# A recommendation model on one NeuronCore: the table scan is taken out, and the last field's rows of 14 tiles are copied one by one through SyncE's and ScalarE's queues

## The chip, the cores and the metric

The kernel runs on one core of a Trainium2 chip. The metric is the device time of one execution in microseconds, as the median of the runs. The engines are named TensorE (PE, and PEld for its weight loads), VectorE (DVE), ScalarE (ACT), GpSimd (POOL) and SyncE (SP). SyncE computes nothing; it issues transfers. TensorE's granted clock is given as a share of 2.4 GHz, and its two levels are 1.2 and 2.4 GHz.

## What is computed

For 2,048 samples, a row of 64 floats is looked up for the user, one for the item, and one in each of 26 sparse tables. The 28 rows side by side (1,792 floats) go through a layer of 128 units with relu and through an output unit with a sigmoid. Row numbers beyond a table are put to its last row.

```python
ue = user_emb[user_ids]
ie = item_emb[item_ids]
se = jax.vmap(lambda t, idx: t[idx], in_axes=(0, 1), out_axes=1)(sparse_tables, sparse_features)
se = se.reshape(se.shape[0], -1)
concat = jnp.concatenate([ue, ie, se], axis=-1)     # 2048 x 1792
h = jax.nn.relu(concat @ W1 + b1)                   # 1792 -> 128
raw = h @ W2 + b2
return jax.nn.sigmoid(raw)
```

The user and item tables have 125,000 rows, each sparse table 12,500.

## The kernel before

The 2,048 samples are 16 tiles of 128, one sample to a partition. A step is two tiles (`SLOTS`), so there are eight steps. A tile's features are 28 columns of 64 floats, which make 14 chunks of 128 features.

**Gathers.** GpSimd fetches a column of a tile with one indirect transfer (line 216): 128 row numbers, one a partition, bring 128 rows of 256 bytes. Its program is nothing but these, in the order of tiles and columns. The two first steps gather all 28 columns of each tile. In the six other steps the last two fields are left out in the first tile, and the last but one in the second: three columns a step, 18 in all, are fetched in another way.

**The scan.** These 18 come out of the two last tables, which are loaded whole (40 transfers of SyncE's queue, lines 195 and 196), split by ScalarE and VectorE into three bfloat16 parts (lines 369 to 372, 305 to 309), and held in SBUF, 100 rows to a partition. For each step VectorE makes 100 masks (line 276), one for each row of a partition's hundred, and TensorE multiplies them with the tables' parts (line 446), so that the wanted rows add up in `picked_ps`. ScalarE moves them (line 390), and they go into the layer's sum through line 472.

**The layer.** The columns of a tile are handled in groups of four chunks, four, four, and one or two single ones. TensorE turns the chunks of a group (`turn`, line 417), ScalarE moves the result to SBUF (`move`, line 357), and TensorE multiplies it by W1 (`multiply`, line 431). VectorE does relu and the product with W2 (line 245). A last activation (line 402) and a transfer by SyncE (line 199) end the kernel. `turn` waits until the group's gathers have landed.

**Row numbers.** They are clamped by VectorE at the start (lines 233 to 237): those of the first two tiles, then all others. ScalarE copies a later tile's numbers to `rows` (line 362) when the tile before in that slot is through.

GpSimd, SyncE, ScalarE, VectorE and TensorE each have a program of their own; they meet at semaphores alone.

Of the kernel before, what the change touches and what calls it, by code (L numbers as in the profile page):

```python
# [8 lines left out]
BF16 = mybir.dt.bfloat16  # L25
# [4 lines left out]
SLOTS = 2  # L30
AHEAD = 2
DMA_INC = 16
GATHERED = [(0, 4), (4, 8), (8, 12), (12, 13)]
FULL = GATHERED + [(13, 14)]
FIRST_SCANNED = 2
SCANNED = 2
BLOCKS = [(0, 0), (0, 1), (1, 0)]
REACH = 100
MASKS = 10
AT_ONCE = 5  # L40
PIECE = 5
LOADED = 2
SPREAD = 112


def rec_mlp(nc, user_ids, item_ids, sparse_ids, user_emb, item_emb, sparse_tables, W1, b1, W2, b2,
# [7 lines left out]
    steps = tiles // SLOTS  # L54
    chunks = features // P
    per_chunk = P // emb
    first_scanned_field = fields - SCANNED
    holders = sparse_vocab // REACH
    scans = steps - FIRST_SCANNED
    width = len(BLOCKS) * P  # L60

    table_cols = [(P * BLOCKS.index((a, 0)), P * sum(t == a for t, _ in BLOCKS)) for a in range(SCANNED)]
    block_cols = [[(a, P * n) for n, (a, slot) in enumerate(BLOCKS) if slot == s] for s in range(SLOTS)]
    rounds = REACH // MASKS
    pieces = SCANNED * REACH // PIECE
    loads = pieces // LOADED
    cols = PIECE * emb
    later_tiles = tiles - SLOTS
    assert item_emb.shape == user_emb.shape and features == (fields + 2) * emb
    assert tiles * P == B and steps * SLOTS == tiles and hidden == P and SCANNED == per_chunk == 2  # L70
    assert GATHERED[-1][1] == chunks - 1 and FULL[-1][1] == chunks
    assert holders * REACH == sparse_vocab and holders <= P and rounds * MASKS == REACH <= 256

    sparse_rows = sparse_tables.rearrange("f v e -> (f v) e")
    widest = max(b - a for a, b in FULL)

    def groups_of(i):
        return FULL if isinstance(i, int) and i < FIRST_SCANNED else GATHERED

    def half(i, s):  # L80

        return groups_of(i) is GATHERED and (SCANNED - 1, s) not in BLOCKS

    def group_base(i):

        if isinstance(i, int) and i < FIRST_SCANNED:
            return i * (SLOTS * len(FULL))
        return i * (SLOTS * len(GATHERED)) + FIRST_SCANNED * SLOTS * (len(FULL) - len(GATHERED))

    def rounds_after(i):  # L90

        tile = [1, 1, 1, 1, 1] if groups_of(i) is FULL else [2, 1, 1, 1]
        assert SLOTS * sum(tile) == rounds
        return tile

    with ExitStack() as ctx:  # L96
# [11 lines left out]
        scan_ids = sb("scan_ids", [1, scans * width], I32)  # L108
        scan_ids_f = sb("scan_ids_f", [1, scans * width])
        wrap = sb("wrap", [P, fields + 2])  # L110
        wrap_later = sb("wrap_later", [P, later_tiles, fields + 2])
        later_rows = sb("later_rows", [P, later_tiles, fields + 2])
        rows = [sb(f"rows{s}", [P, fields + 2], U32) for s in range(SLOTS)]
        warm = sb("warm", [1, 1])
        w1 = sb("w1", [P, chunks, hidden])
        w1_scan = sb("w1_scan", [P, SCANNED, hidden])
# [5 lines left out]
        numbers = sb("numbers", [P, REACH + 1])  # L122
        x = [sb(f"x{s}", [P, features]) for s in range(SLOTS)]
# [4 lines left out]
        loaded_rows = [sb(f"loaded_rows{k}", [holders, LOADED * cols]) for k in range(2)]  # L128

        high_mid = sb("high_mid", [holders, SCANNED * REACH, 2 * emb], BF16)  # L130
        low = sb("low", [holders, SCANNED * REACH, 2 * emb], BF16)
        zeros = sb("zeros", [holders, width], BF16)
        wanted = sb("wanted", [holders, width])
        reach_of = sb("reach_of", [holders, width], BF16)
        mask = [sb(f"mask{k}", [holders, width], BF16) for k in range(MASKS)]
        picked = sb("picked", [P, width])

        xt_ps = [psum(f"xt_ps{k}", [P, widest * P]) for k in range(2)]
        h_ps = [psum(f"h_ps{s}", [P, 512]) for s in range(SLOTS)]
        split_ps = [psum(f"split_ps{k}", [P, 512]) for k in range(2)]  # L140
        spread_ps = split_ps[0]
        reach_of_ps = psum("reach_of_ps", [P, 512])
        picked_ps = psum("picked_ps", [P, 512])
        reach_words = reach_of_ps.bitcast(U32)[:holders, :width // 2]
        reach_ps = reach_of_ps.bitcast(BF16)[:holders, :width]

        pair_loaded = sem("pair_loaded")
        fields_loaded = sem("fields_loaded")
        scan_ids_loaded = sem("scan_ids_loaded")
        scan_ids_ready = sem("scan_ids_ready")  # L150
        index_step = sem("index_step")
        rows_ready = sem("rows_ready")
        later_rows_ready = sem("later_rows_ready")
        weights_loaded = sem("weights_loaded")
        scan_loaded = sem("scan_loaded")
        head_loaded = sem("head_loaded")
        ones_ready = sem("ones_ready")
        zeros_ready = sem("zeros_ready")
        gathered = [[sem(f"gathered_{s}_{g}") for g in range(len(FULL))] for s in range(SLOTS)]
# [5 lines left out]
        rows_in = [sem(f"rows_in_{k}") for k in range(2)]  # L165
        loads_used = sem("loads_used")
        split_in = sem("split_in")
        split_step = sem("split_step")
        split_done = sem("split_done")
        ids_spread = sem("ids_spread")  # L170
        reach_step = sem("reach_step")
        mask_ready = sem("mask_ready")
        mask_used = sem("mask_used")
        picked_ready = sem("picked_ready")
        picked_moved = sem("picked_moved")
        y_ready = sem("y_ready")
        stored = sem("stored")

        block = ctx.enter_context(nc.Block())

        @block.sync
        def _(sp):
            sp.dma_start(pair_ids[:, 0, :], user_ids.rearrange("(p t) -> p t", p=P)).then_inc(pair_loaded, DMA_INC)
            sp.dma_start(eye[:], ident).then_inc(weights_loaded, DMA_INC)
            sp.dma_start(b1_row[:], b1.rearrange("(a n) -> a n", a=1)).then_inc(weights_loaded, DMA_INC)
            sp.dma_start(w1[:], W1.rearrange("(c p) n -> p c n", p=P)).then_inc(weights_loaded, DMA_INC)

            for a in range(SCANNED):
                table = sparse_tables[first_scanned_field + a].rearrange("(p r) e -> p (r e)", r=REACH)
# [12 lines left out]
        @block.gpsimd  # L202
        def _(pool):
            def gather_tile(i, s, groups, last_field):
                parts = [range(first * per_chunk, last * per_chunk) for first, last in groups]
                if last_field:
                    parts.append([fields + 1])
                for g, part in enumerate(parts):
                    for f in part:
                        if f in (0, 2):  # L210


                            pool.wait_ge(rows_ready, i * (2 * SLOTS) + (2 * s + 1 + f // 2))  # L213
                            pool.nop(nofuse=True)  # L214
                        table = (user_emb, item_emb)[f] if f < 2 else sparse_rows
                        nc.gpsimd.indirect_dma_start(  # L216
                            out=x[s][:, f * emb:(f + 1) * emb], out_offset=None, in_=table,
                            in_offset=bass.IndirectOffsetOnAxis(ap=rows[s][:, f:f + 1], axis=0),
                            element_offset=max(f - 2, 0) * sparse_vocab * emb,
                        ).then_inc(gathered[s][g], DMA_INC)  # L220

            with pool.Fori(0, FIRST_SCANNED) as i:
                for s in range(SLOTS):
                    gather_tile(i, s, FULL, False)
            with pool.Fori(FIRST_SCANNED, steps) as i:  # L225
                for s in range(SLOTS):
                    gather_tile(i, s, GATHERED, half(i, s))

        @block.vector
        def _(dve):  # L230

            def table_rows(ids, w, to, size, counter, n, done):
                nc.vector.tensor_scalar(w, ids, 0.0, float(size), ALU.is_lt, ALU.mult).then_inc(counter, 1)
                dve.wait_ge(counter, n + 1)
                nc.vector.tensor_tensor(w, w, ids, ALU.add).then_inc(counter, 1)
                dve.wait_ge(counter, n + 2)
                nc.vector.tensor_scalar(to, w, 0.0, float(size - 1), ALU.max, ALU.min).then_inc(done, 1)

            def head(i, s):


                dve.wait_ge(multiplied, group_base(i) + ((s + 1) * len(groups_of(i)) + AHEAD))

# [296 lines left out]
```

## Time and profile before

| | |
|---|---|
| median of 2 runs | 551.0 us (550.92 to 551.08) |
| profiled execution, from the first to the last instruction | 548.5 us |
| GpSimd busy | 406.1 us, 74% |
| TensorE matmul busy | 385.4 us, 70% |
| VectorE busy | 288.2 us, 53% |
| ScalarE busy | 76.7 us, 14% |
| moved by DMA | 22.25 MB, 41 GB/s on the mean |

The first row is the time that is compared; the second is that of the one execution from which all rows below are taken. Busy times overlap, since the engines work beside each other. GpSimd's 406.1 us lie almost wholly in line 216.

### The profile page before, as it was taken

The page shows a single profiled execution, that of the slowest core. Times are in us where ns is not written, and L with a number is a line of the kernel's source. Part 1 is how long each engine was busy: PE and PEld are TensorE (multiplying, and loading weights), DVE is VectorE, ACT ScalarE, POOL GpSimd, SP SyncE. Part 2 cuts the span into 40 slices and gives each one's busy share as a digit, 9 for nine tenths or more (in the row PEclk, how much of TensorE's full clock was granted, in tenths as well). Part 3 has the DMA queues.
Part 4 walks back from the last instruction along what each step waited for, and adds up shares of the span by engine and source line. Part 5 has one row for each costly group of instructions (what it writes and reads, how often), then busy time and mean ns, then how long its engine had stood idle before and what let it go on. Part 6 is the DMA issues. An engine that isn't in the chain of part 4 may idle for free.

```text
span 548.5 us, 10904 instructions
## 1 busy us (share of the span) xinstructions
PE 385.4 (70%) x3146; PEld 316.5 (58%) x3146; DVE 288.2 (53%) x803; ACT 76.7 (14%) x192; POOL 406.1 (74%) x434
## 2 busy tenths in 40 slices
PE   0342331898699799797979979699796979952443
PEld 0231320696667668586767857578585866842232
DVE  6558887786286457463673635646365563600000
ACT  2245554000010001000010100101001000100000
POOL 5777777777777777777777777777777777777773
PEclk9999999999799999797997979989797897975555
DMA  7445554333333333233323333333233333333331
GB/s 170 72 73 121 119 120 73 29 27 27 28 28 28 27 26 28 26 26 26 26 26 26 27 26 27 26 26 26 25 27 28 25 28 27 28 26 26 28 26 16
DMA packets 20141, 22.25 MB, mean 41 GB/s; under 512 B 8310, under 2 KB 10743, under 8 KB 20123
## 3 DMA queue, kind: packets, MB, share of 16 engines
q0 software_dynamic: 13760, 14.12, 31.0%
q1 hardware_dynamic: 5322, 7.40, 4.6%
q10 hardware_dynamic: 1042, 0.48, 0.4%
q8 instruction: 13, 0.21, 0.1%
q14 instruction: 4, 0.03, 0.0%
HBM read 21.96 MB, written 0.01 MB: 40 GB/s over the span
## 4 chain that ended last, share of the span: by engine, by line
POOL 72%; issue 25%; DMA 1%; PE 1%; POOLq 1%; ACT 0%; DVE 0%; ACTq 0%; DVEq 0%
POOL x L216 72%; DMA x<-L_rec_sparse_tables_dram,rows 1%; DMA field_ids<-n_r_sparse_features_dram 1%; PE h_ps L431 1%; PE xt_ps L417 0%; POOLq L96 0%; POOLq L225 0%; ACT xt L357 0%; PE h_ps L435 0%; POOLq L213 0%; POOLq L214 0%; ACTq L330 0%; ACT y L402 0%; DVE weighed L245 0%; ACT xt L356 0%
## 5 line engine op out<-in xcount | busy, mean ns | idle before, releaser
L216 POOL DMA_INDIRECT x<-L_rec_sparse_tables_dram,rows x398 | 375.6, 944 | 121.3 <-issue 121.3
L276 DVE TENSOR_SCALAR mask<-reach_of_ps,numbers 125x384 bf16<-125x384 bf16 x600 | 203.2, 410 | 157.9 <-PE picked_ps L446 156.5
L446 PE MATMUL picked_ps<-mask,high_mid 125*128 125x256 bf16 (+1 forms) x1200 | 214.2, 261 | 4.6 <-issue 1.0
L446 PE MATMUL picked_ps<-mask,low 125*128 125x256 bf16 (+1 forms) x1200 | 209.6, 258 | 0.0
L417 PE MATMUL xt_ps<-eye,x 128*128 128x128 f32 x212 | 46.6, 344 | 114.4 <-DMA x<-L_rec_sparse_tables_dram,rows 114.3
L446 PEld LDWEIGHTS picked_ps<-mask,high_mid 125*128 125x128 bf16 (+1 forms) x1200 | 104.9, 103 | 32.3 <-issue 17.9
L446 PEld LDWEIGHTS picked_ps<-mask,low 125*128 125x128 bf16 (+1 forms) x1200 | 102.5, 103 | 11.6
L417 PEld LDWEIGHTS xt_ps<-eye,x 128*128 128x128 f32 x212 | 30.1, 172 | 125.0 <-DMA x<-L_rec_sparse_tables_dram,rows 123.2
L431 PE MATMUL h_ps<-w,xt 128*128 128x128 f32 x424 | 76.0, 326 | 31.4 <-ACT xt L357 30.3
L357 ACT COPY xt<-xt_ps 128x512 f32<-128x512 f32 (+1 forms) x68 | 33.3, 490 | 393.9 <-PE xt_ps L417 393.0
L431 PEld LDWEIGHTS h_ps<-w,xt 128*128 128x128 f32 x424 | 63.7, 226 | 39.5 <-ACT xt L357 36.5
L245 DVE SCALAR_TENSOR_TENSOR weighed<-h_ps,w_all 128x128 f32<-128x128 f32 x16 | 4.6, 290 | 70.0 <-PE h_ps L435 40.2
L305 DVE TENSOR_TENSOR split_ps<-split_ps,high_mid 125x320 f32<-125x320 f32 x40 | 19.8, 495 | 11.3 <-ACT split_ps L372 10.9
L307 DVE CAST high_mid<-split_ps 125x320 f32 x40 | 19.7, 492 | 5.9 <-DVE split_ps L305 0.2
L309 DVE TENSOR_TENSOR low<-split_ps,high_mid 125x320 f32 x40 | 19.7, 492 | 4.9
L216 POOL DMA_INDIRECT x<-in_L_rec_user_emb_dram,rows x16 | 15.2, 952 | 8.3 <-issue 4.6
L372 ACT COPY split_ps<-loaded_rows 125x320 f32<-125x320 f32 x40 | 17.2, 429 | 18.9 <-DVE low L309 18.5
L369 ACT CAST high_mid<-loaded_rows 125x320 bf16<-125x320 f32 x40 | 18.2, 456 | 5.1 <-DMA loaded_rows<-L_rec_sparse_tables_dram 4.5
L216 POOL DMA_INDIRECT x<-in_L_rec_item_emb_dram,rows x16 | 15.1, 944 | 4.9 <-issue 4.9
L469 PE MATMUL h_ps<-b_row,ones_row 1*128 1x128 f32 x32 | 11.7, 463 | 1.5 <-DVE weighed L245 1.5
L454 PE MATMUL split_ps<-scan_ids_f,ones_row 1*128 (+1 forms) x12 | 6.2, 596 | 8.7 <-DVE low L309 8.7
L472 PE MATMUL h_ps<-w_scan,picked 128*128 128x128 f32 x36 | 11.6, 457 | 0.0
(41 smaller groups left out, 70.0 us busy)
## 6 DMA issues: line engine op xcount, KB each, us to landing
x<-L_rec_sparse_tables_dram,rows POOLq DMA_INDIRECT x398, 3.3
loaded_rows<-L_rec_sparse_tables_dram SPq DMA_DIRECT2D x20, 280.0 KB
w<-in_L_rec_W_dram SPq DMA_DIRECT2D x1, 896.0 KB
loaded_rows<-L_rec_sparse_tables_dram SPq DMA_DIRECT2D x20, 32.5 KB
x<-in_L_rec_user_emb_dram,rows POOLq DMA_INDIRECT x16
x<-in_L_rec_item_emb_dram,rows POOLq DMA_INDIRECT x16
field_ids<-n_r_sparse_features_dram ACTq DMA_DIRECT2D x1, 208.0 KB, 3.0
w_scan<-in_L_rec_W_dram ACTq DMA_DIRECT2D x4, 32.0 KB
```

The lines of the kernel that those rows point to most:

```text
L216: nc.gpsimd.indirect_dma_start(out=x[s][:, f * emb:(f + 1) * emb], out_offset=None, in_=table, in_offset=bass.IndirectOffsetOnAxis(ap=rows ...
L276: nc.vector.tensor_scalar(mask[k][:], reach_ps, numbers[:holders, bass.ds(j * MASKS + k, 1)], None, ALU.is_equal).then_inc(mask_ready, 1)
L305: nc.vector.tensor_tensor(rest, rest, high_mid[:, here, :emb], ALU.subtract).then_inc(split_step, 1)
L307: nc.vector.tensor_copy(high_mid[:, here, emb:], rest).then_inc(split_step, 1)
L309: nc.vector.tensor_tensor(low[:, here, :emb], rest, high_mid[:, here, emb:], ALU.subtract).then_inc(split_done, 1)
L357: nc.scalar.copy(xt[n % 2][:, :size], xt_ps[n % 2][:, :size]).then_inc(moved, 1)
L369: nc.scalar.copy(high_mid[:, m * PIECE:(m + 1) * PIECE, :emb], piece)
L372: nc.scalar.copy(split_ps[m % 2][:holders, :cols].rearrange("p (r e) -> p r e", e=emb), piece).then_inc(split_in, 1)
L417: mm = nc.tensor.transpose(xt_ps[n % 2][:, (c - first) * P:(c - first + 1) * P], x[s][:, c * P:(c + 1) * P], eye[:])
L431: mm = nc.tensor.matmul(h_ps[s][:, :hidden], xt[n % 2][:, (c - first) * P:(c - first + 1) * P], w1[:, c, :], start=False, stop=(c == group ...
L446: mm = nc.tensor.matmul(picked_ps[:, at:at + size], part[:, bass.ds(j * MASKS + (a * REACH + k), 1), :].rearrange("p r e -> p (r e)"), mas ...
L469: nc.tensor.matmul(h_ps[s][:, :hidden], ones_row[:], b1_row[:], start=True, stop=False)
```

## The change

The scan goes with everything that served it: the table loads, the split, the masks, `picked` and the row copies between steps. There are no steps any more; every tile has its own `x[t]` and its own semaphores, all row numbers are clamped at the start, and GpSimd's program is written out without a loop. It gathers all columns of all tiles but one: the last field of the 14 tiles from 2 to 15 (`SINGLES`).

The rows of that field are copied one at a time. A transfer of one row of 256 bytes takes its source address from a register. SyncE's queue has the tiles 2, 4, 6, 8, 10, 12, 14 and 15, in this order and without a wait between them; ScalarE's queue has 3, 5, 7, 9, 11 and 13, twelve copies behind each of its first 64 moves. The row numbers of these tiles are clamped by VectorE on one partition (1 x 1,792), and a load of four numbers to registers stands before every four copies. `turn` of a tile's last group waits for the tile's 128 copies too. Each tile now has five groups, and TensorE turns the next group before it multiplies the present one.

```diff
+GROUPS = [(0, 4), (4, 8), (8, 12), (12, 13), (13, 14)]
+SP_TILES = [2, 4, 6, 8, 10, 12, 14, 15]
+ACT_TILES = [3, 5, 7, 9, 11, 13]
+SINGLES = SP_TILES + ACT_TILES
+AT_ONCE = 4
+ACT_SHARE = 12
...
+        last_field = sparse_tables[fields - 1]
+        def row_copies(queue, which, t, count):
+            at = SINGLES.index(t) * P
+            for p in range(count[0], count[1], AT_ONCE):
+                _, ids = nc.values_load_multi_w_load_instructions(
+                    single_rows[0:1, at + p:at + p + AT_ONCE], [which], min_val=0, max_val=sparse_vocab - 1,
+                    skip_runtime_bounds_check_because="VectorE has put them between 0 and the last row")
+                for k, r in enumerate(ids):
+                    queue.dma_start(x[t][p + k:p + k + 1, (columns - 1) * emb:], last_field[bass.ds(r, 1), :]).then_inc(copied[t], DMA_INC)
...
-                with sp.Fori(0, loads // (2 * SCANNED)) as r:
-                    for k in range(2):
-                        part = table[:, bass.ds(r * (2 * LOADED * cols) + k * LOADED * cols, LOADED * cols)]
-                        sp.wait_ge(loads_used, r * 2 + (a * loads // SCANNED + k + 1))
-                        sp.dma_start(loaded_rows[k][:SPREAD, :], part[:SPREAD]).then_inc(rows_in[k], DMA_INC)
-                        sp.dma_start(loaded_rows[k][SPREAD:, :], part[SPREAD:]).then_inc(rows_in[k], DMA_INC)
+            sp.wait_ge(single_rows_ready, 1)
+            for t in SP_TILES:
+                row_copies(sp, mybir.EngineType.SP, t, (0, P))
...
+            for t in range(tiles):
+                for g, (first, last) in enumerate(GROUPS):
+                    for f in range(first * per_chunk, last * per_chunk):
+                        if f == columns - 1 and t in SINGLES:
+                            continue
+                        nc.gpsimd.indirect_dma_start(
...
+            table_rows(single_ids[:], single_wrap[:], single_rows[:], sparse_vocab, 8, single_rows_ready)
...
+                    nc.scalar.copy(xt[n % 2][:, :size], xt_ps[n % 2][:, :size]).then_inc(moved, 1)
+                    for q in range(n * ACT_SHARE, (n + 1) * ACT_SHARE, AT_ONCE):
+                        if q < len(ACT_TILES) * P:
+                            row_copies(act, mybir.EngineType.Activation, ACT_TILES[q // P], (q % P, q % P + AT_ONCE))
...
+                pe.wait_ge(gathered[t][g], ((last - first) * per_chunk - alone) * DMA_INC)
+                if alone:
+                    pe.wait_ge(copied[t], P * DMA_INC)
...
+            turn(*steps[0])
+            for now, then in zip(steps, steps[1:]):
+                turn(*then)
+                multiply(*now)
+            multiply(*steps[-1])
```

SyncE's queue before, in the first of its two loops over the tables (an ISA row works on registers, and `loaded_rows` is the buffer of table rows):

```order
L190 ISA
L195 ISA
L195 DMA loaded_rows<-in_L_rec_sparse_tables_dram 112x640
L196 ISA
L196 DMA loaded_rows<-in_L_rec_sparse_tables_dram 13x640
L194 REGISTER_ALU
L195 ISA
L195 DMA loaded_rows<-in_L_rec_sparse_tables_dram 112x640
```

SyncE's queue in the change, behind the load of W1; the ten rows are the beginning of 256 such groups (`single_rows` holds the clamped row numbers):

```order
L119 DMA w<-in_L_rec_W_dram 128x14x128
L106 TENSOR_LOAD single_rows
L110 ISA
L110 DMA x<-in_L_rec_sparse_tables_dram 1x64
L110 ISA
L110 DMA x<-in_L_rec_sparse_tables_dram 1x64
L110 ISA
L110 DMA x<-in_L_rec_sparse_tables_dram 1x64
L110 ISA
L110 DMA x<-in_L_rec_sparse_tables_dram 1x64
```

The 40 transfers of whole table parts have become 1,024 transfers of one row each, each behind an instruction on registers, with a load of four numbers ahead of every four.

ScalarE before, in the second step, at the end of which it moves what was picked (`xt` is a turned group, `rows` the numbers for the gathers):

```order
L357 COPY xt<-xt_ps 128x512 x3
L357 COPY xt<-xt_ps 128x128 x2
L362 CAST rows<-later_rows 128x2
L362 CAST rows<-later_rows 128x26
L390 COPY picked<-picked_ps 128x384
```

ScalarE in the change, at its first move; three such groups of a load and four copies stand behind each of the first 64 moves:

```order
L197 COPY xt<-xt_ps 128x512
L106 TENSOR_LOAD single_rows
L110 ISA
L110 DMA x<-in_L_rec_sparse_tables_dram 1x64
L110 ISA
L110 DMA x<-in_L_rec_sparse_tables_dram 1x64
L110 ISA
L110 DMA x<-in_L_rec_sparse_tables_dram 1x64
L110 ISA
L110 DMA x<-in_L_rec_sparse_tables_dram 1x64
L106 TENSOR_LOAD single_rows
```

Its moves now have transfers between them, which it has to issue itself before the next move.

TensorE at the end of the program before (`h_ps` is the layer's sum):

```order
L431 MATMUL h_ps<-w,xt 128x128 x4
L417 MATMUL xt_ps<-eye,x 128x128
L420 MATMUL xt_ps<-eye,x 64x128
L431 MATMUL h_ps<-w,xt 128x128
L435 MATMUL h_ps<-w_scan,xt 128x128
```

And in the change:

```order
L218 MATMUL xt_ps<-eye,x 128x128 x4
L231 MATMUL h_ps<-w,xt 128x128 x4
L218 MATMUL xt_ps<-eye,x 128x128
L231 MATMUL h_ps<-w,xt 128x128 x4
L218 MATMUL xt_ps<-eye,x 128x128
L231 MATMUL h_ps<-w,xt 128x128 x2
```

The multiplication of the last but one group (one chunk, the first of the two in the last row) now stands behind the turning of the last one, and the half chunk of line 435 is a whole one.

## Rows read from the trace of the kernel before

**Rows 1.** Busy us of each engine, share of the span, and instructions.

```profile
PE 385.4 (70%) x3146; PEld 316.5 (58%) x3146; DVE 288.2 (53%) x803; ACT 76.7 (14%) x192; POOL 406.1 (74%) x434
```

**Rows 2.** Chain that ended last: share of the span by engine.

```profile
POOL 72%; issue 25%; DMA 1%; PE 1%; POOLq 1%; ACT 0%; DVE 0%; ACTq 0%; DVEq 0%
```

**Rows 3.** Line 216: ns min/median/max of a gather; then GpSimd's idle us before, times.

```profile
L216 POOL DMA_INDIRECT x<-L_rec_sparse_tables_dram,rows x398: 940/944/987, 6.9 to 539.9; - x199
...
  issue: 130.7, 429
```

**Rows 4.** In order of time, the start: start us, duration us, engine, line, operation.

```profile
2.95 0.16 DVE L235 TENSOR_TENSOR wrap<-wrap,pair_ids 128x2 f32<-128x2 f32 x1
3.15 0.17 DVE L237 TENSOR_SCALAR rows<-wrap 128x2 uint32<-128x2 f32 x1
...
4.22 1.08 POOL L216 DMA_INDIRECT x<-in_L_rec_user_emb_dram,rows  x1 [3.77 <-DVE rows L237]
...
6.98 0.34 DVE L233 TENSOR_SCALAR wrap_later<-field_ids 128x364 f32<-128x364 int32 x1
...
7.35 0.54 DVE L235 TENSOR_TENSOR wrap_later<-wrap_later,field_ids 128x364 f32<-128x364 f32 x1
...
7.92 0.35 DVE L237 TENSOR_SCALAR later_rows<-wrap_later 128x364 f32<-128x364 f32 x1
```

**Rows 5.** In order of time, the end.

```profile
539.59 1.12 PE L417 MATMUL xt_ps<-eye,x 128*128 128x128 f32 x4 [7.00 <-DMA x<-L_rec_sparse_tables_dram,rows]
539.95 0.94 POOL L216 DMA_INDIRECT x<-L_rec_sparse_tables_dram,rows  x1 [0.30 <-issue]
...
541.38 2.08 PE L431 MATMUL h_ps<-w,xt 128*128 128x128 f32 x8 [0.67 <-ACT xt L357]
543.04 0.23 PEld L417 LDWEIGHTS xt_ps<-eye,x 128*128 128x128 f32 x1
...
545.12 0.79 PE L435 MATMUL h_ps<-w_scan,xt 64*128 64x128 f32 x2
```

**Rows 6.** Waits of SyncE's queue: us in total, times, longest us.

```profile
SPq L199 <- ACT y L402: 460.5, 1, 460.5
```

**Rows 7.** ScalarE's moves, a group: busy us, mean ns, idle before it and its releaser.

```profile
L357 ACT COPY xt<-xt_ps 128x512 f32<-128x512 f32 (+1 forms) x68 | 33.3, 490 | 393.9 <-PE xt_ps L417 393.0
```

**Rows 8.** SyncE's queue in order of time: start us, us to issue.

```profile
1.71 0.33 SPq L185 DMA_DIRECT2D b_row<-in_L_rec_b_dram  x1
2.09 0.39 SPq L186 DMA_DIRECT2D w<-in_L_rec_W_dram  x1
...
19.88 0.32 SPq L195 DMA_DIRECT2D loaded_rows<-L_rec_sparse_tables_dram  x1
20.38 0.32 SPq L196 DMA_DIRECT2D loaded_rows<-L_rec_sparse_tables_dram  x1
```

**Rows 9.** Line 195 on SyncE's queue: ns min/median/max of each instruction.

```profile
L195 SPq FUSED_REGOPS  x20: 37/44/57, 6.4 to 85.1; - x20
...
L195 SPq DMA_DIRECT2D loaded_rows<-L_rec_sparse_tables_dram x20: 317/317/349, 6.5 to 85.2; - x20
```

**Rows 10.** DMA queues (packets, MB, share of 16 engines); issues (KB, us to landing).

```profile
q0 software_dynamic: 13760, 14.12, 31.0%
q1 hardware_dynamic: 5322, 7.40, 4.6%
...
pair_ids<-in_r_item_ids_dram ACTq DMA_DIRECT2D x1, 8.0 KB, 1.7
...
out_dram<-y SPq DMA_DIRECT2D x1, 8.0 KB, 1.4
```

**Rows 11.** The last 28 us: busy us by engine, granted clock, DMA share, GB/s.

```profile
520.00:548.00 28.00, 12.12 (x45) 9.21 (x44) 0.30 (x2) 2.48 (x6) 16.01 (x17) 0.50 0.26 21
```

**Rows 12.** ScalarE's queue in order of time: start us, us to issue.

```profile
2.63 0.62 ACTq L337 DMA_DIRECT2D w_scan<-in_L_rec_W_dram  x1
3.28 0.61 ACTq L338 DMA_DIRECT2D w_scan<-in_L_rec_W_dram  x1
```

More of the change, by code:

```diff
@@ L24 @@
 F32 = mybir.dt.float32
-BF16 = mybir.dt.bfloat16
 I32 = mybir.dt.int32
@@ L53, in rec_mlp @@
     tiles = B // P
-    steps = tiles // SLOTS
     chunks = features // P
     per_chunk = P // emb
[L57 to L72, printed above, removed]
-    sparse_rows = sparse_tables.rearrange("f v e -> (f v) e")
[L75 to L94, printed above, removed]
+    columns = fields + 2
+    widest = max(b - a for a, b in GROUPS)
+    groups = len(GROUPS)
+    assert item_emb.shape == user_emb.shape and features == columns * emb
+    assert tiles * P == B and hidden == P and GROUPS[-1][1] == chunks
+    sparse_rows = sparse_tables.rearrange("f v e -> (f v) e")
     with ExitStack() as ctx:
@@ L121, in rec_mlp @@
         eye = sb("eye", [P, P])
-        numbers = sb("numbers", [P, REACH + 1])
-        x = [sb(f"x{s}", [P, features]) for s in range(SLOTS)]
+        x = [sb(f"x{t}", [P, features]) for t in range(tiles)]
         xt = [sb(f"xt{k}", [P, widest * P]) for k in range(2)]
@@ L203, in _ @@
         def _(pool):
[L204 to L214, printed above, removed]
+            for t in range(tiles):
+                for g, (first, last) in enumerate(GROUPS):
+                    for f in range(first * per_chunk, last * per_chunk):
+                        if t == 0 and f in (0, 2):
+                            pool.wait_ge(rows_ready, 1 + f // 2)
+                        if t == 1 and f == 0:
+                            pool.wait_ge(rows_ready, 4)
+                        if f == columns - 1 and t in SINGLES:
+                            continue
@@ L219, in gather_tile @@
                             element_offset=max(f - 2, 0) * sparse_vocab * emb,
[L220 to L227, printed above, removed]
+                        ).then_inc(gathered[t][g], DMA_INC)
@@ new lines, in _ @@
+            dve.wait_ge(single_ids_loaded, DMA_INC)
+            table_rows(single_ids[:], single_wrap[:], single_rows[:], sparse_vocab, 8, single_rows_ready)
+            nc.vector.memset(ones_row[:], 1.0).then_inc(ones_ready, 1)
+            dve.wait_ge(head_loaded, 2 * DMA_INC)
+            for t in range(tiles):
+                dve.wait_ge(multiplied, (t + 1) * groups)
+                if t > 0:
+                    dve.wait_ge(raw_ready, t)
+                nc.vector.scalar_tensor_tensor(
+                    out=weighed[:], in0=h_ps[t % 2][:, :hidden], scalar=0.0, in1=w2_all[:], op0=ALU.max,
+                    op1=ALU.mult, accum_out=raw[:, t:t + 1]).then_inc(raw_ready, 1)
@@ L378, in step @@
-            def step(i, scan):
-                for s in range(SLOTS):
-                    for g in range(len(groups_of(i))):
-                        move(i, s, g)
-                        if isinstance(i, int) and i == 0:
-                            for m in range(split_per_group):
-                                split_piece((s * len(FULL) + g) * split_per_group + m)
-                    if not (isinstance(i, int) and i == steps - 1):
-                        next_rows(i, s)
-                if scan is not None:
-                    act.wait_ge(picked_ready, scan + 1)
-                    nc.scalar.copy(picked[:], picked_ps[:, :width]).then_inc(picked_moved, 1)
@@ L392, in _ @@
-            split_per_group = pieces // (SLOTS * len(FULL))
-            act.wait_ge(later_rows_ready, 2)
-            step(0, None)
-            step(1, 0)
-            with act.Fori(FIRST_SCANNED, steps - 1) as i:
-                step(i, i - 1)
-            step(steps - 1, None)
+            act.wait_ge(single_rows_ready, 1)
+            for t in range(tiles):
+                for g, (first, last) in enumerate(GROUPS):
+                    n = t * groups + g
+                    size = (last - first) * P
+                    act.wait_ge(turned, n + 1)
+                    if n >= 2:
+                        act.wait_ge(multiplied, n - 1)
+                    nc.scalar.copy(xt[n % 2][:, :size], xt_ps[n % 2][:, :size]).then_inc(moved, 1)
+                    for q in range(n * ACT_SHARE, (n + 1) * ACT_SHARE, AT_ONCE):
+                        if q < len(ACT_TILES) * P:
+                            assert t < ACT_TILES[q // P]
+                            row_copies(act, mybir.EngineType.Activation, ACT_TILES[q // P], (q % P, q % P + AT_ONCE))
@@ L500, in _ @@
-            step(steps - 2, steps - 3, True, None)
-            step(steps - 1, None, True, None)
+            steps = [(t, g) for t in range(tiles) for g in range(groups)]
+            turn(*steps[0])
[3 more added lines that the diff above has]
+            multiply(*steps[-1])
 _INS = ['r_user_ids', 'r_item_ids', 'r_sparse_features', 'L0_rec_user_emb', 'L0_rec_item_emb',
```

286 lines of the change are left out of this document (47 added, 239 removed).

## Prediction

> **What bounds the kernel now.** I read the busy shares first [rows 1]. GpSimd is the busiest engine with 406.1 us of 548.5, yet only 74%, so the share alone doesn't name it as the bound. The chain that ended last does: 72% of it is GpSimd, whose only work there is the gather of line 216, and 25% is "issue", time in which an engine waits for nothing that the profile shows [rows 2]. The view of that line explains the 25%: a gather takes 0.944 us, hardly more at worst (0.987), and in front of 429 gathers GpSimd stood 130.7 us in all, 0.30 us each [rows 3]. In the order of time the first gather starts at 4.22 us [rows 4] and the last at 539.95 us [rows 5]; these 430 gathers give (539.95 - 4.22) / 429 = 1.249 us from start to start, without a hole. So the kernel is one row of 430 gathers; the rest is 4.2 us ahead of it and 8.6 us behind it. The table scan (TensorE, VectorE) lies beside that row. SyncE's queue stands still for 460.5 us until the output can go [rows 6], and ScalarE waits 393.0 us for TensorE [rows 7]: that idle time is what the change wants to use.
>
> **What goes.** The scan, its masks, the splitting of the tables and 40 table loads cost nothing today, since the gathers cover them. Taking them away gives nothing by itself either: the gather's time hardly varies (0.940 to 0.987 us [rows 3]), with VectorE's masks beside it or without.
>
> **GpSimd.** The scan stood in for 18 gathers (three per step, six steps). The changed kernel gathers everything but the last field of 14 tiles: 16 x 28 - 14 = 434, four more than before. 4 x 1.249 = 5.0 us. If GpSimd stays the bound, the span is 548.5 + 5.0 = 553.5 us.
>
> **SyncE: the term that decides.** It issues 8 x 128 = 1,024 one-row copies, by the order above each behind one register instruction, and before every four copies a TENSOR_LOAD of four row numbers: 256 of these.
>
> The copy can be read off. Before, SyncE also issues transfers whose addresses come from registers, in pairs, lines 195 and 196. From the start of one to the start of the next is 20.38 - 19.88 = 0.50 us [rows 8], and so in all later pairs. It is made of 44 ns for the register arithmetic, 317 ns for the issue [rows 9], and a register move and gaps. Is a transfer of a single row cheaper? The first of a pair has 112 rows and the second 13, and both take 0.32 us; line 185 loads a single row of 512 bytes and takes 0.33 [rows 8]. So no: 0.50 us. 1,024 x 0.50 = 512 us, before any load.
>
> The load of four numbers has no row before. Below it lies a register instruction that touches no memory, 37 to 57 ns, median 44 [rows 9]; above it a whole transfer from issue to landing, 1.7 us for 8 KB [rows 10]. It is a read of SBUF for which the queue has to wait, since the next instruction needs the value. The nearest rows are the smallest instructions that read SBUF, 0.16 to 0.17 us on VectorE for two elements a partition [rows 4]. One such pass for all four numbers would be 0.17 us, one for each 4 x 0.165 = 0.66 us. A register takes one word, so I take the four reads: 0.66 us, an estimate. 256 x 0.66 = 169 us.
>
> The Trainium skill ("DMA: Bandwidth & Descriptors", section "Latency and other measured facts") gives a register load from memory a floor of about 600 ns; by it the sum below would be 686 us. "Runtime: NRT & Kernel Launch" (section "Instruction fetch mechanics") says about 200 ns for each register, even in bulk; that would be 0.8 us a load and 737 us in the sum. No run shown so far has such a load.
>
> SyncE may start when VectorE has clamped the numbers. The three instructions on 364 elements take 0.34, 0.54 and 0.35 us, one on two 0.17 [rows 4], so some 2 ns an element over all three; 1,792 elements on one partition: about 4 us. They begin near 7 us (today the last numbers are done at 8.3 us [rows 4], and about 1.3 us for tile 1 falls away). Start: 11 us.
>
> Behind the last copy: its landing, 1.4 and 1.7 us by two small transfers [rows 10], I take 1.7. Then the tail: today from the last transposes at 543.04 to the end, 5.5 us [rows 5]. In the changed order TensorE's multiplication of the group before stands behind the waiting transposes, but part of it runs beside ScalarE's copy, and it replaces the half chunk of line 435 (0.79 us [rows 5]): 5.5 us again. That tail runs at a granted clock of 0.50 today, the lower level, 1.2 GHz [rows 11], so a TensorE that has less to do loses nothing there.
>
> Sum: 11 + 512 + 169 + 1.7 + 5.5 = 699 us. The profiled execution was 548.5 us against a median of 551.0, so 2.5 us lie around the span: **702 us**.
>
> What waits behind it: with 0.665 us a copy SyncE needs 85 us a tile, GpSimd 27 x 1.249 = 33.7 us. SyncE serves every second tile, so it falls behind GpSimd's 67 us a pair; tile 2 is ready at 11 + 85 = 96 us, ahead of its gathers (4.2 + 83 x 1.249 = 108), tile 4 at 181 us, behind them (4.2 + 137 x 1.249 = 175). From there TensorE's transposes of the last group wait for SyncE, and the lead grows. GpSimd would be through at about 546 us, with tile 15 lacking only its last field.
>
> **ScalarE** has 768 copies, 12 behind each of its first 64 moves: 12 x 0.50 + 3 x 0.66 + 0.49 (mean of its copies [rows 7]) = 8.5 us a move, 542 us in all, done near 553. It is then far ahead of SyncE's end.
>
> **Rivals.**
> *The loads are hidden or tiny (no change).* With a load of L the copies are in time if 11 + 512 + 256 L + 7.2 < 553.5, so L below 0.09 us. At the register instruction's 44 ns it would hold, SyncE being through at 534. Then GpSimd decides: 553.5 + 2.5 = 556 us, 0.9% above today. For it: SyncE does nothing else. Against: a read of SBUF below 0.09 us is about half of the smallest instruction on SBUF in [rows 4].
>
> *The load is one pass.* L = 0.17: 11 + 512 + 44 + 7.2 + 2.5 = 576 us. This is the lower end of my own case; half way from 0.66 to 1.7 is 1.18 us, 835 us, the upper end.
>
> *The load is a round trip like a transfer's*, 1.7 us: 11 + 512 + 435 + 7.2 + 2.5 = 968 us.
>
> *ScalarE becomes the bound.* Its queue issues static transfers 0.65 us apart (3.28 - 2.63) where SyncE needs 0.38 (2.09 - 1.71) [rows 8, 12]. Those fall in the stretch in which the 896 KB of line 186 are on their way, so they may only be crowded. If not, its copies cost 0.65 + (0.50 - 0.38) = 0.77 us, a move 12 x 0.77 + 1.98 + 0.49 = 11.7 us, 64 of them 749: 760 us, then three tiles' groups at about 13 us a tile (by the tail, 1.12 + 2.08 = 3.2 us for a group of four [rows 5]) and the tail: 760 + 39 + 5.5 + 2.5 = 807 us.
>
> *One DMA engine becomes the bound.* SyncE's queue has 5,322 packets in 4.6% of 16 engines' span, 404 / 5,322 = 76 ns a packet [rows 10]. With a row and a semaphore packet per copy, and all 1,792 copies on one engine, that is 272 us, beside the gathers' 31% [rows 10] of 548.5 = 170: 442 us, less than the span. It would decide only from 0.21 us a copy, and if each held its engine for the shortest landing, 1.4 us, it would be 2,509 us. [...]
>
> *Faster.* The gathers might go quicker with no scan beside them. 2% off, 540 us, needs (540 - 2.5 - 4.2 - 8.6) / 433 = 1.212 us a gather, 3% less than today. Against: 0.940 to 0.987 us in all 398 of line 216's rows [rows 3].
>
> **How the numbers follow.** My case, SyncE bound with a load of 0.17 to 1.18 us: 0.72. ScalarE bound: 0.08. No change: 0.11. The long round trip: 0.05. One engine: 0.02. Faster: 0.02. The likeliest gives 702 us. The range 572 to 835 us holds the first two, 0.80, and leaves 0.20 out. A measurement here can tell about 2% from no change: slower 0.72 + 0.08 + 0.05 + 0.02 = 0.87, same 0.11, faster 0.02.
>
> **What would show it.** SyncE's queue without a hole from about 11 us to near the end, 0.50 us between copies of a group of four, a TENSOR_LOAD row near 0.66 us; GpSimd's last gather at about 545 us with 1.249 us between starts; TensorE's transposes waiting for line 110's transfers from tile 4 on; the chain running through SyncE's queue. It is wrong if the load shows below 0.1 us, if copies stand closer than 0.50 us, or if ScalarE's queue ends last.

## The result and the profile after

The changed kernel takes 614.9 us (median of 2 runs, 614.0 and 615.8) against 551.0 us: a ratio of 1.116, with a 95% interval of 1.112 to 1.120. It is slower by 64 us. The profiled execution was the one of 615.8 us, with a span of 613.7 us.

Busy times of the engines in the changed kernel (to be held against [rows 1]), and the chain that ended last by engine (against [rows 2]):

```profile
PE 175.6 (29%) x704; PEld 143.0 (23%) x704; DVE 12.1 (2%) x48; ACT 38.4 (6%) x83; POOL 412.8 (67%) x438
...
POOL 66%; issue 31%; PE 1%; DMA 1%; POOLq 0%; DVE 0%; ACT 0%; DVEq 0%; ACTq 0%
```

The scan is gone from TensorE and VectorE, GpSimd's gathers are still there, and "issue" has grown from 25% to 31%. Where the growth lies is seen at the end of the program (start us, duration us, engine, line; against [rows 5]):

```profile
539.96 68.55 SPq L110 DMA_DIRECT2D x<-L_rec_sparse_tables_dram  x119
...
547.44 0.94 POOL L140 DMA_INDIRECT x<-L_rec_sparse_tables_dram,rows  x1 [0.30 <-issue]
...
549.72 0.42 PE L218 MATMUL xt_ps<-eye,x 128*128 128x128 f32 x1
...
550.18 0.27 ACT L197 COPY xt<-xt_ps 128x128 f32<-128x128 f32 x1 [1.33 <-PE xt_ps L218]
609.50 0.18 PEld L218 LDWEIGHTS xt_ps<-eye,x 128*128 128x128 f32 x1 [58.59 <-issue]
```

GpSimd starts its last gather at 547.44 us, and three microseconds later TensorE and ScalarE have done all but the last group and the multiplication of the one before, which stands behind it. SyncE's copies run on alone (119 of them from 540 us on), and TensorE stands still for 58.6 us until the last has landed. The profile puts this wait down to "issue", since it ties no landing to it; it is the wait for the tile's copies, which stands there in the program, and it is gone where SyncE is through in time (sp_six, below). The windows of the same stretch (busy us by engine in the order of [rows 11], granted clock, DMA share, GB/s) show an idle core:

```profile
500.00:550.00 50.00, 22.65 (x118) 20.80 (x119) 0.90 (x6) 6.51 (x14) 36.79 (x39) 0.60 0.34 28
550.00:608.00 58.00, 1.10 (x9) 0.91 (x8) 0.00 (x0) 0.27 (x1) 0.00 (x0) 0.53 0.00 1
```

The DMA engines move 1 GB/s there. It is SyncE's issuing that takes the time. Its two lines, ns min/median/max, then the first and the last start in us (against [rows 9]):

```profile
L106 SPq TENSOR_LOAD <-single_rows x256: 460/557/769, 11.3 to 606.3; - x128
...
L110 SPq FUSED_REGOPS  x1024: 46/46/51, 11.8 to 608.1; - x171
L110 SPq MOVE x<-L_rec_sparse_tables_dram x1024: 29/29/29, 11.9 to 608.2; - x171
L110 SPq DMA_DIRECT2D x<-L_rec_sparse_tables_dram x1024: 224/225/315, 12.0 to 608.3; - x171
```

From the first load to the last there are 255 groups in 606.3 - 11.3 = 595 us: 2.333 us for a load and four copies, without a hole. 0.557 us of it is the load, 4 x (0.046 + 0.029 + 0.225) = 1.20 us the copies' instructions, and 0.58 us lie between the instructions. GpSimd's line is as before, 0.944 us a gather with 0.30 us ahead of each, but for its longest gather (against [rows 3]):

```profile
L140 POOL DMA_INDIRECT x<-L_rec_sparse_tables_dram,rows x402: 940/944/2854, 6.2 to 547.4; - x134
...
  issue: 132.2, 433
```

### The profile page after: what moved, and what is told of

It is laid out like the page before. It is cut to its first block, busy times and chain, and to the rows that moved or that the text cites. A ratio compares the mean times of both kernels' runs of the same rounds, so it can differ in the third digit from the quotient of the medians.

```text
span 613.7 us, 8014 instructions
## 1 busy us (share of the span) xinstructions
PE 175.6 (29%) x704; PEld 143.0 (23%) x704; DVE 12.1 (2%) x48; ACT 38.4 (6%) x83; POOL 412.8 (67%) x438
## 4 chain that ended last, share of the span: by engine, by line
POOL 66%; issue 31%; PE 1%; DMA 1%; POOLq 0%; DVE 0%; ACT 0%; DVEq 0%; ACTq 0%
POOL x L140 66%; PE h_ps L231 1%; DMA x<-L_rec_sparse_tables_dram,rows 1%; DMA pair_ids<-in_r_user_ids_dram 0%; PE xt_ps L218 0%; POOLq L49 0%; ACT y L204 0%; DVE weighed L173 0%; DVE rows L154 0%; DVE wrap L150 0%; DVE wrap L152 0%; DVEq L49 0%; ACTq L203 0%
## 5 line engine op out<-in xcount | busy, mean ns | idle before, releaser
L140 POOL DMA_INDIRECT x<-L_rec_sparse_tables_dram,rows x402 | 382.3, 951 | 122.7 <-issue 122.7
L231 PE MATMUL h_ps<-w,xt 128*128 128x128 f32 x448 | 117.7, 430 | 282.9 <-ACT xt L197 282.9
L231 PEld LDWEIGHTS h_ps<-w,xt 128*128 128x128 f32 x448 | 97.9, 314 | 306.2 <-ACT xt L197 305.9
L218 PE MATMUL xt_ps<-eye,x 128*128 128x128 f32 x224 | 63.2, 414 | 152.7 <-issue 76.4
L218 PEld LDWEIGHTS xt_ps<-eye,x 128*128 128x128 f32 x224 | 45.7, 221 | 156.5 <-issue 95.6
L197 ACT COPY xt<-xt_ps 128x512 f32<-128x512 f32 (+1 forms) x80 | 36.6, 458 | 569.0 <-issue 414.6
L228 PEld LDWEIGHTS h_ps<-b_row,ones_row 1*128 1x128 f32 x32 | 7.8, 300 | 5.1 <-issue 5.0
L152 DVE TENSOR_TENSOR single_wrap<-single_wrap,single_ids 1x1792 f32<-1x1792 f32 x1 | 2.0, 2011 | 0.0
L173 DVE DVE_READ_ACCUMULATOR weighed<-h_ps,w_all 128x1 f32 x16 | 1.3, 84 | 0.0
```

Of the source, the lines that this page charges most:

```text
L140: nc.gpsimd.indirect_dma_start(out=x[t][:, f * emb:(f + 1) * emb], out_offset=None, in_=table, in_offset=bass.IndirectOffsetOnAxis(ap=rows ...
L152: nc.vector.tensor_tensor(w, w, ids, ALU.add).then_inc(index_step, 1)
L173: nc.vector.scalar_tensor_tensor(out=weighed[:], in0=h_ps[t % 2][:, :hidden], scalar=0.0, in1=w2_all[:], op0=ALU.max, op1=ALU.mult, accum_ ...
L197: nc.scalar.copy(xt[n % 2][:, :size], xt_ps[n % 2][:, :size]).then_inc(moved, 1)
L218: mm = nc.tensor.transpose(xt_ps[n % 2][:, (c - first) * P:(c - first + 1) * P], x[t][:, c * P:(c + 1) * P], eye[:])
L228: nc.tensor.matmul(h_ps[t % 2][:, :hidden], ones_row[:], b1_row[:], start=True, stop=False)
```

## The experiments

Three questions were open. Is SyncE's row of loads and copies the whole cause, or do the copies also crowd the gathers and ScalarE? What sets the price of a load? What sets the price of a copy, which came out at less than the row it was taken from?

### SyncE's share made smaller: sp_six

```diff
-SP_TILES = [2, 4, 6, 8, 10, 12, 14, 15]
+SP_TILES = [2, 4, 6, 8, 10, 12]
```

> Tiles 14 and 15 are gathered by GpSimd again: SyncE copies 768 rows, GpSimd has 436 gathers. If SyncE's row of loads and copies alone makes the change slower, it is through at 11 + 768 x 0.583 = 459 us and GpSimd ends last: 547.4 + 2 x 1.25 + 3.3 + 5.5 + 2.5 = 561 us. If the copies also slow the gathers or ScalarE (the rival of the crowded DMA engines or of ScalarE's queue), it stays well above 570 us.

Measured: 561.6 us, a ratio of 1.020 (1.018 to 1.022). SyncE is through with its last load at 456.3 us and then waits 95.0 us for the output:

```profile
SPq L124 <- ACT y L204: 95.0, 1, 95.0
```

Two tiles fewer on SyncE and two gathers more on GpSimd take 53 us off. The 64 us are SyncE's row, less the 11 us by which this run is still above the kernel before, and those are GpSimd's: 436 gathers for 430, and 3 us that are explained below.

### ScalarE's copies taken away: sp_alone

```diff
-ACT_TILES = [3, 5, 7, 9, 11, 13]
+ACT_TILES = []
```

> ScalarE copies no rows; its six tiles are gathered whole (440 gathers), SyncE's 1,024 copies stay as in the change. Theory A, SyncE is slowed by nothing but its own instructions: 2.333 us for a load and four copies as before, through at 608 us, about 614 us in all, though GpSimd has six gathers more and 768 copies are gone. Theory B, the two queues crowd each other: the issue of a copy falls below 225 ns or the load below 557 ns, and the time falls towards 595 us or less.

Measured: 613.8 us, one run. The issue on SyncE is 224/225/316 ns and the load the same as with ScalarE's 768 copies beside it:

```profile
L106 SPq TENSOR_LOAD <-single_rows x256: 460/557/723, 9.6 to 604.2; - x128
```

(604.2 - 9.6) / 255 = 2.332 us a group. ScalarE's copies don't slow SyncE's queue at this rate; theory A holds, and the rival of crowded queues falls for SyncE. Whether SyncE's copies slow ScalarE's was not tried.

### How many numbers a load brings: sp_load2 and sp_load16

```diff
-                row_copies(sp, mybir.EngineType.SP, t, (0, P))
+                row_copies(sp, mybir.EngineType.SP, t, (0, P), 16)
```

The last argument, new in `row_copies`, is the count of numbers that one load brings; in sp_load2 it is 2.

> SyncE loads sixteen row numbers at a time (64 loads); ScalarE keeps four. Theory A, fixed price: about 0.6 us a load, 7.3 us a group of sixteen, SyncE through at 11 + 64 x 7.3 = 478 us; then GpSimd's 434 gathers end last, about 559 us. Theory B, a price for each number: 2.2 us a load, 9.0 us a group, SyncE through at 587 us, about 595 us.

Measured: 559.6 us, a ratio of 1.016 (1.014 to 1.018). One load for sixteen copies, a quarter of the loads, takes 55 us off, and GpSimd is the bound again: SyncE waits 22.9 us for the output. The load itself, though, is neither 0.6 nor 2.2 us:

```profile
L106 SPq TENSOR_LOAD <-single_rows x64: 1163/1231/1407, 11.2 to 522.4; - x64
```

> SyncE loads two row numbers at a time instead of four (512 loads); ScalarE keeps four. Theory A, the load has a fixed price: a load of two takes about 0.53 us where one of four took 0.557; a group of two copies lasts 0.175 + 0.53 + 0.462 + 0.264 = 1.43 us, SyncE is through at 11 + 512 x 1.43 = 743 us, about 751 us in all. Theory B, a price for each number (the step of the prediction, four reads of 0.14 us): 0.28 us a load, 1.18 us a group, about 623 us in all.

Measured: 863.3 us, one run, worse than either theory gives. A load of two numbers takes longer than one of four:

```profile
L106 SPq TENSOR_LOAD <-single_rows x512: 634/727/892, 11.2 to 854.5; - x171
```

Neither theory stands: 0.727, 0.557 and 1.231 us for 2, 4 and 16 numbers are not on a line. The first load of two, before any copy is under way, already takes 0.67 us, so the copies beside it aren't the reason. A copy's issue takes 258 ns here instead of 225; why is open.

### The price of a load by itself: load_price

No row is copied for the result here; all 448 columns are gathered. SyncE makes twelve loads of each size, with a test copy behind each (here for eight numbers):

```diff
+            for k in range(12):
+                _, ids = nc.values_load_multi_w_load_instructions(single_rows[0:1, 64 * k:64 * k + 8], [mybir.EngineType.SP],
+                    min_val=0, max_val=sparse_vocab - 1, skip_runtime_bounds_check_because=why)
+                sp.dma_start(scratch[0][:1, k * emb:(k + 1) * emb], field0[bass.ds(ids[-1], 1), :]).then_inc(tried, DMA_INC)
```

> All 448 columns are gathered and no row is copied for the result. SyncE makes twelve loads each of 1, 2, 3, 4, 5, 8, 12, 16 and 32 numbers, one test copy behind each. Theory A, numbers are read by fours and what is left over one by one: 4, 8, 12, 16, 32 numbers take 497 + 222 ns for each further four (497, 719, 941, 1,163, 2,051), 1, 2 and 3 take 334 ns each (334, 668, 1,002), 5 about 830. Theory B, a fixed price of some 333 ns and 56 ns a number, and the slow load of two in the run before came from its neighbours: 389, 445, 500, 557, 613, 780, 1,005, 1,230, 2,125. Beside it VectorE does four instructions on 1 x 1,792 fp32 elements behind the tiles 2 (one input, in SBUF, fp32 out), 4 (two inputs), 6 (one input, int32 out) and 8 (a copy). In the change two gathers near 7 and 9 us lasted 1.98 and 2.85 us while VectorE clamped the numbers on one partition; if these instructions hold GpSimd up, gathers beside some of the four kinds last longer than 0.944 us, by about the length of those instructions; if the start of the kernel did it, none does. The time in all is GpSimd's, about 577 us and what the held gathers add.

The loads of 1, 2, 3, 4, 5, 8, 12, 16 and 32 numbers, in this order (ns min/median/max):

```profile
L127 SPq TENSOR_LOAD <-single_rows x12: 478/504/512, 11.2 to 21.9; - x12
...
L132 SPq TENSOR_LOAD <-single_rows x12: 641/700/886, 24.2 to 37.6; - x12
...
L137 SPq TENSOR_LOAD <-single_rows x12: 835/884/900, 39.6 to 54.5; - x12
...
L142 SPq TENSOR_LOAD <-single_rows x12: 468/518/545, 56.7 to 67.6; - x12
...
L147 SPq TENSOR_LOAD <-single_rows x12: 707/738/819, 69.5 to 83.2; - x12
...
L152 SPq TENSOR_LOAD <-single_rows x12: 696/744/772, 85.4 to 98.7; - x12
...
L157 SPq TENSOR_LOAD <-single_rows x12: 911/965/1033, 101.0 to 117.0; - x12
...
L162 SPq TENSOR_LOAD <-single_rows x12: 1131/1192/1218, 119.4 to 137.7; - x12
...
L167 SPq TENSOR_LOAD <-single_rows x12: 2025/2084/2092, 140.5 to 168.6; - x12
```

One number costs as much as four (504 and 518 ns), five as much as eight (738 and 744), and from four on each further four add some 224 ns: (2,084 - 518) / 7. Two and three cost 196 and 184 ns more for each number that is left over. All nine times fit a load that reads four numbers at once, and what doesn't fill a four one by one: about 300 ns, and some 180 to 225 ns a read. Theory A had the grouping right and the single number wrong (334 against 504 ns). By this the prediction's "four reads" for the four numbers of the kernel are one.

The time in all was 585.0 us, one run, against 576.5 in the next experiment, which has the same gathers. Thirteen gathers beside VectorE's test instructions last 1.3 to 1.82 us instead of 0.944, 8.2 us more together; see the last section.

### The price of a copy by itself: issue_price

Again all columns are gathered. SyncE issues twelve test transfers of each shape with the address from a register, then with a fixed one (here 13 rows):

```diff
+            for k in range(12):
+                r = bass.ds(ids[k % 4], 13)
+                sp.dma_start(scratch[0][:13, k * emb:(k + 1) * emb], field0[r, :]).then_inc(tried, DMA_INC)
```

> All 448 columns are gathered; neither queue copies rows. SyncE instead issues small test transfers into a buffer that nobody reads: 12 each of 1, 2, 13, 16, 112 and 128 rows of 256 bytes, first with the address from a register, then with a fixed one, then 10 of one row of 1,024 bytes, then 12 single rows that change the source tensor each time. What is read is the time of one issue. Theory A, the number of rows (and so of DMA engines that are told) sets it: about 225 ns for one row, 317 ns for 13 and more, no difference for 1,024 bytes or a changed tensor. Theory B, a transfer like the one before it is cheap: 225 ns in all repeated rows whatever their shape, 317 ns or more where the tensor changes. The time in all is GpSimd's: 448 gathers, about 577 us.

Register-addressed transfers of 1, 2, 13, 16, 112 and 128 rows of 256 bytes, in this order, then one row of 1,024 bytes with a fixed address (ns min/median/max to issue):

```profile
L132 SPq DMA_DIRECT2D scratch<-L_rec_sparse_tables_dram x12: 227/228/306, 11.7 to 15.6; - x12
...
L137 SPq DMA_DIRECT2D scratch<-L_rec_sparse_tables_dram x12: 236/237/238, 16.8 to 20.5; - x12
...
L142 SPq DMA_DIRECT2D scratch<-L_rec_sparse_tables_dram x12: 311/317/324, 21.9 to 26.9; - x12
...
L147 SPq DMA_DIRECT2D scratch<-L_rec_sparse_tables_dram x12: 320/369/371, 28.4 to 33.5; - x12
...
L152 SPq DMA_DIRECT2D scratch<-L_rec_sparse_tables_dram x12: 317/376/382, 36.1 to 41.2; - x12
...
L157 SPq DMA_DIRECT2D scratch<-L_rec_sparse_tables_dram x12: 359/381/579, 43.4 to 48.8; - x12
...
L192 SPq DMA_DIRECT2D scratch<-L_rec_sparse_tables_dram x10: 243/252/253, 92.5 to 95.1; - x10
```

The number of rows sets the price up to about 16, and hardly beyond: 228 ns for one, 317 for 13, 369 for 16, 381 for 128. A row of four times the bytes costs nothing more (252 ns, as do single rows of 256 bytes with a fixed address), and single rows that change the source each time have medians of 252 to 273 ns. Theory A holds in that the rows set the price, though it had 317 ns for 16 rows and more too; B falls. So the 13-row transfer, 317 ns here as in the kernel before, was the wrong neighbour for a single row. The transfers of 112 rows don't agree so well, 376 ns here and 317 in [rows 9] with rows of 2,560 bytes; why was not tried. The single row of line 185, 0.33 us, sits among the first transfers of the program, and there the changed kernel's take 0.32 us or more too; why was not tried.

### Byte addresses: byte_rows

What stands between the load and the copy can be taken away too. VectorE stores (row + 25 x 12,500) x 256, and the copy takes that as a byte offset into the tables:

```diff
-queue.dma_start(x[t][p + k:p + k + 1, (columns - 1) * emb:], last_field[bass.ds(r, 1), :])
+queue.dma_start(x[t][p + k:p + k + 1, (columns - 1) * emb:].bitcast(mybir.dt.uint8), last_field[:, bass.ds(r, emb * 4)])
```

> VectorE stores the rows' byte addresses, so that no register instruction stands between load and copy; SyncE loads sixteen at a time, ScalarE four. SyncE: by the test transfers that reused a register, 0.32 to 0.33 us a copy instead of 0.417: 64 x (1.23 + 16 x 0.33 + 0.1) = 423 us, through at 435 us instead of 530. GpSimd's 434 gathers end last: about 559 us, no change against the load of sixteen.

Measured: 560.3 us, a ratio of 1.017 (1.015 to 1.019), GpSimd's time as expected. SyncE's register arithmetic (FUSED_REGOPS) is gone, and its last copy starts at 434.3 us, where it is 530.2 with the same loads of sixteen in sp_load16:

```profile
L110 SPq MOVE x<-L_rec_sparse_tables_dram x1024: 29/29/29, 13.6 to 434.2; - x171
L110 SPq DMA_DIRECT2D x<-L_rec_sparse_tables_dram x1024: 227/228/467, 13.6 to 434.3; - x171
```

(434.3 - 13.6) / 1,023 = 0.411 us a copy, loads included, where the change has 0.583.

### Scan and copies together: scan_and_copy

The scan costs the kernel before nothing (its gathers take the 0.944 us that they take in the change), and copies that are in time take gathers from GpSimd. So the kernel before keeps its scan, and SyncE copies one more column (field 23, column 25) of the first tile of each of the six later steps, sixteen byte addresses a load:

```diff
+            for i in range(FIRST_SCANNED, steps):
+                sp.wait_ge(rows_ready, i * (2 * SLOTS) + 1)
+                for p in range(0, P, AT_A_TIME):
+                    _, at = nc.values_load_multi_w_load_instructions(
+                        copy_list[0:1, (i - FIRST_SCANNED) * P + p:(i - FIRST_SCANNED) * P + p + AT_A_TIME],
+                        [mybir.EngineType.SP], min_val=0, max_val=(fields * sparse_vocab - 1) * emb * 4,
+                        skip_runtime_bounds_check_because="VectorE has put them between 0 and the last row")
+                    for k, r in enumerate(at):
+                        sp.dma_start(x[0][p + k:p + k + 1, COPIED * emb:(COPIED + 1) * emb].bitcast(mybir.dt.uint8),
+                                     table_bytes[:, bass.ds(r, emb * 4)]).then_inc(copied, DMA_INC)
```

> The kernel before with its scan, in which SyncE, idle there for 460 us, copies one column of the first tile of each of the six later steps: 768 rows, sixteen byte addresses a load. GpSimd has 424 gathers instead of 430. If copies of SyncE that are ready in time cost GpSimd nothing, the time falls by 6 x 1.249 = 7.5 us to 543.4 us. SyncE needs 128 x 0.41 = 52 us of each step's 65 us. If they come late or crowd the table loads and the gathers, less or nothing is gained.

Measured: 542.8 us against 550.9 in the same comparison, a ratio of 0.985 (0.984 to 0.987). It beats both kernels, the one before by the 7.5 us of six gathers and half a microsecond more. That is 1.5%: the interval excludes no change, though it is less than the 2% that the prediction calls one. The chain is GpSimd's to the same shares as in [rows 2], 72% and 25%, and SyncE waits for the tile's buffer at the head of each of the six steps, 34.7 us ahead of the first and these ahead of the others (us in total, times, longest):

```profile
SPq L214 <- ACT rows L392: 58.1, 5, 13.0
```

SyncE has some 11 us to spare in a step, too little for a second column.

## Why the prediction came out as it did

**The bound.** The direction and the mechanism are borne out: SyncE's queue without a hole from 11.3 us on, GpSimd through long before it, TensorE's last transposes waiting for the copies. The chain of the profile doesn't run through SyncE's queue, as had been expected; the stretch stands there as "issue". That SyncE's row is the whole cause is shown by sp_six and sp_load16, where it ends in time and the 64 us shrink to 9 to 11.

**Where it failed: the sum is 87 us too high.** The forecast was 702 us, +151 instead of +64. The failed steps are the two prices in SyncE's term. "So no: 0.50 us" for a copy: copies next to each other stand 0.42 to 0.46 us apart (closer than 0.50 us, a sign of being wrong that the prediction names itself), since a single row is issued in 225 ns and not in the 317 of 13 rows. "I take the four reads: 0.66 us" for a load: it takes 0.557, and not as four reads of 0.165 us: by load_price it is one read of some 220 ns and about 300 ns that the prediction had at nothing. That the two errors nearly cancel is luck; for sixteen numbers four times the forecast, 2.64 us, stands against 1.231. Together a group was to last 4 x 0.50 + 0.66 = 2.66 us and lasts 2.333; 256 x 0.327 = 84 us. Of these (0.66 - 0.557) x 256 = 26 us are the load's and 57 us the copies' with the gaps. Most of the rest is the tail: 5.2 us from the last copy's issue to the end, where landing and tail were to take 7.2.

**The load beside the Trainium skill.** Its floor of about 600 ns ("DMA: Bandwidth & Descriptors", section "Latency and other measured facts") is 8% above the 557 ns measured, nearer than the 0.66 us taken from rows; a floor it is not here, as loads of four by themselves take 518 ns. Its 200 ns for each register ("Runtime: NRT & Kernel Launch", section "Instruction fetch mechanics") doesn't agree with these loads, which read SBUF: 800 ns against 557 for four, and 3.2 us against 1.23 for sixteen. Here some 220 ns are the price of a read, which brings four numbers.

**ScalarE.** 8.5 us a move were forecast, done near 553 us. Its loads run from 20.1 to 501.0 us, and its last copy starts at 503.4: (503.4 - 20.1) / 64 = 7.6 us a move. Its price for an issue is 235 ns beside SyncE's 225, so the 0.62 us of [rows 12] belongs to the start, and the rival in which ScalarE is the bound falls. What the prediction left out is that TensorE waits for these moves: it needs five a tile, 38 us by 7.6 us each, where GpSimd gathers a tile in 34.

**GpSimd.** 1.249 us a gather and a last start near 545 us: it is 547.4. The four gathers are right; what was left out is nearly 3 us at the start, from VectorE's clamping.

**Who waits from when.** TensorE was to wait for SyncE from tile 4 on. It does so twice, for tile 14 (18.1 us, up to 536.05 us) and for tile 15 (58.6 us). The profile has three waits without a name, but the third is the 18.84 us ahead of TensorE's first instruction. From some 150 us to ScalarE's last copy, near 504 us, TensorE waits for ScalarE's moves instead, and those stand behind ScalarE's copies ("issue"):

```profile
PEld xt_ps L218 <- issue: 95.6, 3, 58.6
...
PEld h_ps L231 <- ACT xt L197: 305.9, 63, 6.5
...
ACT xt L197 <- issue: 414.6, 59, 7.5
```

With 0.583 us a copy SyncE needs 75 us a tile instead of 85, so it falls behind later too: in sp_alone, where ScalarE copies nothing and TensorE's waits for its moves shrink to 3.8 us, the first wait for SyncE is at tile 12 (4.2 us).

**The rivals.** "No change" had its point of decision right: SyncE has to be through by some 547 us. With loads of sixteen it is, and the time is 559.6, where 556 had been worked out without VectorE's 3 us. The rival of one DMA engine falls: SyncE's and ScalarE's queues hold 0.9% and 0.4% of 16 engines' span, which would be a fifth of a single engine, all other transfers included.

## What to carry to other kernels

A queue that only issues transfers has a throughput like any engine: multiply instructions by the time between starts before giving it "free" work, and count what feeds each transfer (the load of its address and the arithmetic on it), not the transfer alone. A price read from a transfer of another shape is a guess, not the price. A queue that also does moves holds up those who wait for the moves. Idle time of a queue is worth using where the work fits its rate, in loads of many numbers, and beside what is hidden already: here the scan should have stayed. How near both queues, filled with byte addresses, would come without it was not tried.

## What the runs showed that was not expected

**Reads by fours.** A register load of one number takes about as long as one of four, and one of two longer (504, 518 and 700 ns).

**VectorE holds GpSimd's gathers up.** In the changed kernel the gathers at 6.25 and 8.54 us last 1.98 and 2.85 us instead of 0.944, beside VectorE's clamping of 1,792 numbers on one partition:

```profile
6.25 1.98 POOL L140 DMA_INDIRECT x<-L_rec_sparse_tables_dram,rows  x1 [0.30 <-issue]
...
7.04 1.07 DVE L150 TENSOR_SCALAR single_wrap<-single_ids 1x1792 f32<-1x1792 int32 x1
8.14 2.01 DVE L152 TENSOR_TENSOR single_wrap<-single_wrap,single_ids 1x1792 f32<-1x1792 f32 x1
8.54 2.85 POOL L140 DMA_INDIRECT x<-L_rec_sparse_tables_dram,rows  x1 [0.30 <-issue]
...
10.19 1.08 DVE L154 TENSOR_SCALAR single_rows<-single_wrap 1x1792 int32<-1x1792 f32 x1
```

In load_price VectorE did four such instructions in the middle of the program:

```profile
125.20 1.30 POOL L186 DMA_INDIRECT x<-L_rec_sparse_tables_dram,rows  x1 [0.30 <-issue]
...
125.30 4.09 DVE L226 TENSOR_SCALAR spare<-single_wrap 1x1792 f32<-1x1792 f32 x4
126.81 1.70 POOL L186 DMA_INDIRECT x<-L_rec_sparse_tables_dram,rows  x1 [0.30 <-issue]
128.81 1.40 POOL L186 DMA_INDIRECT x<-L_rec_sparse_tables_dram,rows  x1 [0.30 <-issue]
```

Three gathers last longer, by 1.57 us together, beside 4.1 us of VectorE, so by less than half of the length that had been expected. The other three kinds stretched gathers in the same way: two inputs by 2.94 us beside 7.8, int32 out by 1.90 and a copy by 1.85 beside 4.1 each. No other gather of that run but those of the start lasts over 1.1 us. So it isn't the start of the kernel; a long instruction of one partition is enough. With 1,024 numbers to clamp instead of 1,792 (sp_alone) the two gathers at the start last 1.58 and 1.66 us. The masks of the kernel before, bfloat16 and in PSUM on one side, stood beside hundreds of gathers and held none up (0.987 us at most in [rows 3]). Nor did the same three steps of clamping on 128 x 364 numbers in [rows 4], 0.34 to 0.54 us each, though they are fp32 in SBUF as well; what decides, the length or something else, is open. The Trainium skill ("GPSIMD Engine Reference", section "Key points") says that GpSimd shares its ways into SBUF with VectorE, and contends with instructions of two SBUF inputs or of a fast mode that uses two ports. The trace agrees for the two-input instruction, 2.01 us, as the gathers beside it show; the others do the same 1,792 elements in 1.07 to 1.09 us, about twice as fast. That the mode is what makes the difference was not tried.
